# Layer 0 of a four-layer graph attention kernel: three of eight blocks in rounded parts instead of two

## The chip, the cores and the metric

The kernel runs on one core of a Trainium2 chip. The metric is the device time of one execution in microseconds (us); lower is better. TensorE (PE) multiplies matrices and loads its stationary operand beside that (PEld), VectorE (DVE), ScalarE (ACT) and GpSimd (POOL) work elementwise, SyncE (SP) issues transfers. Each engine takes its own list of instructions in order and waits on semaphores that other engines raise.

## The reference, cut to what matters

The input is x, 8192 rows of 128 numbers, and adj, an 8192 x 8192 matrix of 0 and 1 as int32 (268 MB). Four attention layers follow each other; after each one the result is added to x and every row is normalised. Layer 0, which the change touches, is

```
h1 = h @ a[:d];  h2 = h @ a[d:]
e = leaky_relu(h1 + h2.T, negative_slope=0.01)
attention = softmax(where(adj > 0, e, NEG_BIG), axis=1)
x = layernorm(x + attention @ h)
```

Layers 1 to 3 have the same form with a weight matrix ahead of it and other slopes.

## The kernel before, in words

The exponential of a leaky relu of a sum is, up to a factor, the maximum of a row term and a column term. So the unnormalised weights of 128 neighbours (a "block" k) against 512 target rows are made by one DVE instruction, max(row term, column term) times the mask bit (`step`, line 1372). TensorE multiplies the block's 128 x 128 values with these weights and adds up over all blocks. A superblock is 512 target rows: 16 superblocks s, each over 64 blocks. The 64 blocks come in four parts m of 16 blocks.

Layer 0 also reads adj. Each part's mask comes as four pieces t (1 MB of int32 each, `load_piece`, SP, line 383). A piece is turned into bytes in `bytes_in`: piece 0 by DVE (`compare_piece`, line 1169), pieces 1 to 3 by ACT with a steep sigmoid (`squash_piece`, line 581). PE then turns the bytes (`turn_piece`, four transposes, line 926) into one of two PSUM banks, ACT copies them into the mask buffer (`keep_piece`, line 595), and SP writes the part's mask to DRAM for the later layers. While part m is multiplied, the pieces of part m + 1 are turned and kept and pieces of part m + 2 are squashed. `turn_piece` of piece t waits until piece t - 2 is kept. DVE may start on the blocks of a part once all four of its pieces are kept.

A block is multiplied in one of two ways (ORDER0, F8, OCT). A full block is one fp32 matmul (line 1046; the profile shows two records for it). A rounded block, a "split", is three fp32r matmuls: ACT rounds the weights (`high_weights0`, line 808), POOL subtracts for the remainder (`low_weights0`, line 494), PE multiplies the rounded weights with the rounded values and with the values' remainder (two matmuls, line 1040), and, after the next full block, the weights' remainder with the rounded values (`low_pass`, line 1015). Of eight blocks two are splits, at every fourth position. The rounded weights have HALVES0 buffers; the buffer of split n is free again when the remainder pass of split n - HALVES0 is done.

All of it is one hand-written order per engine. In ACT's list the part m of a superblock is (`superblock0` of ACT, from line 811): keep 0, high 1, keep 1, squash 1, keep 2, high 2, keep 3, squash 2, high 3, squash 3, high 0 of the next part. The sums of the superblock before are copied out at the head of part 0 (`keep_sums`), PE turns them there (`natural_sums`), DVE's tail makes the row moments in part 1, POOL raises them to a power (`norm`), and ACT writes the normalised rows at the end of part 1 (`normalise`: four activations, a wait for them, and a DMA issue). The next superblock's row term is made at the end of part 0 (`exp_w` and `high_diag`, then `low_diag`); an exponential makes ACT load another table, and the next squash loads the sigmoid's again. PE spreads the row term in part 2 (`spread_w`).

SP's list is, for each part: four loads, each once the piece ahead of it in its buffer is squashed; then a wait until the part's four pieces are kept; then the write of the mask.

Of the kernel before, what the change touches and what calls it, by code (L numbers as in the profile page):

```python
# [8 lines left out]
TILES = 4  # L9
# [2 lines left out]
PB = 2 * CHUNKS  # L12
PCOLS = PB * P
RING = 8
SPLITS0 = 4
HALVES0 = 2
SLOTS0 = 2
OCT = 8
F8 = 6
ORDER0 = [0, 1, 2, 6, 3, 4, 5, 7]  # L20
QB = 4
QUADS = PB // QB
OCTS = PB // OCT
S8 = OCT - F8
PF = OCTS * F8
PS = OCTS * S8
THIRDS = [0, 3, 6, 9, 12]
SIXTHS = [0, 1, 2, 3, 4]
LAYERS = 4
AHEAD = 1  # L30
JOIN = 26
# [1 line left out]
COMPARED = 1  # L33
# [11 lines left out]
ACT = mybir.ActivationFunctionType  # L45
# [18 lines left out]
def gat4(nc, x, adj, a0, w1, b1, a1, w2, b2, a2, w3, a3, out):  # L64
# [3 lines left out]
    PARTS = NB // PB  # L68
# [5 lines left out]
    with ExitStack() as ctx:  # L74
# [22 lines left out]
        wcol = sb("wcol", [P, NB], F32)  # L97
        w_diag = sb("w_diag", [P, 2, TILES, P], F32R)
        w_rows = sb("w_rows", [P, W], F32)
        w_high = sb("w_high", [P, NB], F32R)  # L100
# [148 lines left out]
        w_high_made = sem("w_high_made")  # L249
# [185 lines left out]
        def _(pool):  # L435
# [68 lines left out]
            def superblock0(s, first, last):  # L504
                for m in range(PARTS):
                    for j in range(PS):
                        if first and j == PS - 1 and m + 1 < PARTS:
                            low_values0(m + 1)
                        low_weights0(s, PS * m + j)
                        if m == 0 and j == PS - 1 and not last:  # L510
                            low_w(s + 1, bass.ds(TILES * (s + 1), TILES))
                        if m == 1 and j == PS - 1 and not first:
                            norm(0, s - 1)
                        if m == 2 and j == 1 and not first:
                            add_new(0, s - 1)

            def superblock(l, s, first):
# [36 lines left out]
        def _(act):  # L554
# [61 lines left out]
            def exp_w(s):  # L616

                w = wcol[:, bass.ds(TILES * s, TILES)]
                act.wait_ge(w_asked, s + 1)

                act.sem_inc(act_waited, 1)
                nc.scalar.activation(w, w, ACT.Exp, scale=1.0 - SLOPE[0]).then_inc(w_made, 1)
                act.wait_ge(w_made, s + 1)

            def line_w(l, s):

# [18 lines left out]

            def high_diag(l, s):

                if l == 0:
                    exp_w(s)
                    nc.scalar.activation(w_high[:, bass.ds(TILES * s, TILES)], wcol[:, bass.ds(TILES * s, TILES)],  # L650
                                         ACT.Copy).then_inc(w_high_made, 1)
                if not (isinstance(s, int) and w_count(l, s) == 0):

                    act.wait_ge(w_spread, w_count(l, s))
                act.sem_inc(act_waited, 1)
                for t in range(TILES):
                    nc.scalar.activation(w_diag[:, 0, t, :], ident[:, :], ACT.Identity,
                                         scale=wcol[:, bass.ds(TILES * s + t, 1)])
# [35 lines left out]
            def between(l):  # L694
                if l:

                    act.wait_ge(x_kept, 16 * (l * S + 1))
                else:
                    act.wait_ge(half_made, 1)
                    for t in range(OPENED):  # L700
                        squash_piece(0, 0, t)
                act.wait_ge(exponents_made, l + 1)
                if l == 0:
                    nc.scalar.activation(ccols[0][:, :], ccols[0][:, :], ACT.Exp)
                nc.scalar.activation(vcol[:, :], vcol[:, :], ACT.Exp).then_inc(exps_made, 1)
                act.wait_ge(exps_made, l + 1)
                if l in HAS_S:
                    high_diag(l, 0)
                if l == 0:
                    for t in range(OPENED):  # L710
                        keep_piece(0, 0, t)
                if l in HAS_S:
                    low_diag(l, 0)
                if l == 0:
                    for t in range(OPENED, TILES):
                        keep_piece(0, 0, t)
                    v = vcol[:, :].rearrange("p (o b) -> p o b", b=OCT)
                    nc.scalar.activation(y0[:, :, DL].rearrange("p (o b) -> p o b", b=F8), v[:, :, 0:F8],
                                         ACT.Copy).then_inc(y0_tagged, 1)
                    act.wait_ge(lcol_made, 1)  # L720
                    for j in range(QUADS):
                        raw_value0(0, j)
                    act.wait_ge(mean_summed, 1)
                    nc.scalar.activation(mean[:, :], mean_sums(0), ACT.Copy, scale=1.0 / N).then_inc(mean_kept, 1)
                    for t in range(COMPARED, TILES):
                        squash_piece(0, 1, t)
                    return
                for q in range(S if l == 1 else AHEAD):
                    high_values(l, q)
                lay_rows(l)  # L730
# [80 lines left out]
            def superblock0(s, first, last):  # L811

                if first:
                    high_weights0(s, 0, 0)
                for m in range(PARTS):
                    end = m == PARTS - 1

                    def squash_next(t):
                        if m + 2 < PARTS or not last:
                            squash_piece(s if m + 2 < PARTS else s + 1, (m + 2) % PARTS, t)  # L820

                    if m == 0 and not first:
                        keep_sums(0, s - 1)
                    for t in range(TILES):
                        if t in (1, 3):
                            high_weights0(s, m, (t + 1) // 2)
                        if not end or not last:
                            keep_piece(s if not end else s + 1, (m + 1) % PARTS, t)
                        if first and not end:
                            if m == 0:  # L830
                                for k in fulls_of(t):
                                    done = value0(1, k, y0[:, full0_of(1, k), 0:DL])
                                done.then_inc(y0_more, 1)
                            raw_value0(m + 1, t)
                        if t == 1:
                            squash_next(1)
                    squash_next(2)
                    high_weights0(s, m, 3)
                    squash_next(3)
                    if m == 0 and not last:  # L840
                        high_diag(0, s + 1)
                    if not end or not last:
                        high_weights0(s if not end else s + 1, (m + 1) % PARTS, 0)
                    if m == 0 and not last:
                        low_diag(0, s + 1)
                    if m == 1 and not first:
                        normalise(0, s - 1)

            def tail(l, s):

# [56 lines left out]
        def _(pe):  # L907
# [100 lines left out]
            def superblock0(s, first, last):  # L1008
# [11 lines left out]
                for m in range(PARTS):  # L1020
                    end = m == PARTS - 1
# [8 lines left out]
                    for c in range(CHUNKS):  # L1030
                        opens, ends = m + c == 0, end and c == CHUNKS - 1
                        for b in range(2):
                            k = at0(c, b)
                            if is_split0(k):
                                n = split0_of(m, k)
                                if first and n % PS == 0:
                                    pe.wait_ge(y0_low, m + 1)
                                pe.wait_ge(high0_made, split0_count(s, n + 1))
                                for part in range(2):
                                    pe.matmul(to, y0_r[:, n, part, :], high0[:, n % HALVES0, :], start=False,  # L1040
                                              stop=False, skip_group_check=True)
                                owed = n
                            else:
                                f = full0_of(m, k)
                                pe.wait_ge(full0_made, full0_count(s, f + 1))
                                pe.matmul(to, y0[:, f, :], full0[:, f % RING, :], start=opens and b == 0, stop=False,  # L1046
                                          skip_group_check=True).then_inc(full0_free, 1)
                                if owed is not None:
                                    low_pass(owed, False)
                                    owed = None  # L1050
                        if first and CHUNKS * m + c in (4, 10, 16, 22):
                            next(constants, None)
                        if c < TILES and (not end or not last):
                            turn_piece(s if not end else s + 1, (m + 1) % PARTS, c)
                        if m == 0 and c == 1 and not first:
                            natural_sums(0, s - 1)
                        if m == 2 and c == 5 and not last:
# [477 lines left out]
```

## Time and profile before

| what | value |
|---|---|
| median of 3 runs | 3194.52 us (3192.53 to 3194.57) |
| the profiled execution's own time | 3197.45 us |
| its span, first to last instruction | 3195.6 us |
| mean granted TensorE clock | 0.991 |
| busy: PE, DVE, ACT, POOL | 98%, 94%, 50%, 59% |
| layer 0's superblocks 1 to 15 | 112 to 1012 us |

Layer 0 takes about the first third of the span. A busy PE is the sum of stretches in which a matmul was in flight; in the timeline a matmul's shown length runs into the next one, so what one costs is read from start to start.

### The profile page before, as it was taken

How to read it: one execution, taken by the hardware profiler on the slowest of the kernel's cores; microseconds unless marked ns; L12 is line 12 of the kernel's file. 1: busy time of each engine (PE TensorE's matmuls, PEld its weight loads, DVE VectorE, ACT ScalarE, POOL GpSimd, SP SyncE). 2: the span in 40 equal slices, each digit the busy share in tenths (PEclk: the TensorE clock that was granted, in tenths of full speed). 3: DMA queues.
4: the chain of work that ended last, by engine and by line, in shares of the span. 5: the costliest groups of instructions: out<-in, count | busy, mean ns of one | idle time of the engine just before them, and what ended most of it. 6: DMA issues, size and time to landing. Idle time of an engine off the chain costs nothing.

```text
span 3195.6 us, 46562 instructions
## 1 busy us (share of the span) xinstructions
PE 3121.0 (98%) x11171; PEld 1968.0 (62%) x11171; DVE 3016.3 (94%) x6620; ACT 1602.2 (50%) x2584; POOL 1875.6 (59%) x1536
## 2 busy tenths in 40 slices
PE   7999999999997999999899999999999999999998
PEld 4555555555554788888466666666655666666665
DVE  7999999999997999999999999999999999999998
ACT  6778778778774300000644444444454444444443
POOL 2333433433433212222888888888887888888886
PEclk9999999999998999999999999999999999999999
DMA  8888988988984344443232322323222323232230
GB/s 319 350 359 345 361 355 341 360 356 340 361 356 180 125 152 150 147 152 142 74 104 89 101 90 89 97 83 102 86 82 80 92 88 102 89 102 89 89 96 29
DMA packets 107566, 567.40 MB, mean 178 GB/s; under 512 B 26704, under 2 KB 27856, under 8 KB 41936
## 3 DMA queue, kind: packets, MB, share of 16 engines
q1 hardware_dynamic: 75840, 541.10, 45.7%
q10 hardware_dynamic: 31632, 25.37, 2.4%
q14 instruction: 74, 0.61, 0.1%
q8 instruction: 20, 0.33, 0.0%
HBM read 482.48 MB, written 71.36 MB: 173 GB/s over the span
## 4 chain that ended last, share of the span: by engine, by line
PE 67%; POOL 15%; issue 12%; DVE 5%; ACT 1%; DMA 0%; POOLq 0%; DVEq 0%; ACTq 0%
PE ps L1046 20%; PE ps L1106 14%; POOL split_lo L476 13%; PE ps L1112 13%; PE ps L1040 4%; PE ps L1121 3%; PE ps L1092 3%; PE ps L1122 3%; PE ps L926 3%; PE ps L1015 2%; DVE split L1372 1%; PE ps L1081 1%; DVE bits_r L1369 1%; DVE full L1372 1%; POOL xsums L464 1%
## 5 line engine op out<-in xcount | busy, mean ns | idle before, releaser
L476 POOL TENSOR_TENSOR split_lo<-split,split_hi 128x512 fp32r<-128x512 f32 x1024 | 1292.8, 1296 | 272.3 <-ACT split_hi L865 270.8
L1112 PE MATMUL ps<-full,y_full 128*128 128x512 f32 x2048 | 1050.3, 594 | 10.1 <-DVE full L1372 10.1
L865 ACT ACTIVATE split_hi<-split 128x512 fp32r<-128x512 f32 x1024 | 620.8, 628 | 744.3 <-DVE split L1372 692.6
L1372 DVE SCALAR_TENSOR_TENSOR full<-ps,ccol,mask 128x512 f32<-128x512 f32 x1280 | 920.4, 745 | 30.1 <-PE ps L965 4.6
L1092 PE MATMUL ps<-split_lo,y_split_r 128*128 128x512 f32 x1024 | 794.5, 776 | 3.1 <-POOL split_lo L476 3.1
L1046 PE MATMUL ps<-full,y 128*128 128x512 f32 x1536 | 763.8, 594 | 2.4 <-DVE full L1372 2.4
L494 POOL TENSOR_TENSOR low<-split,high 128x512 fp32r<-128x512 f32 x256 | 327.6, 1280 | 557.0 <-ACT high L808 557.0
L1372 DVE SCALAR_TENSOR_TENSOR split<-ps,ccol,mask 128x512 f32<-128x512 f32 x768 | 571.1, 744 | 0.0
L1106 PE MATMUL ps<-bits_r,y_r 128*128 128x512 f32 x2048 | 473.1, 392 | 8.9 <-POOL y_r L484 5.3
L1112 PEld LDWEIGHTS ps<-full,y_full 128*128 128x128 f32 x2048 | 382.3, 189 | 102.1 <-DVE full L1372 12.8
L1106 PEld LDWEIGHTS ps<-bits_r,y_r 128*128 128x128 f32 x2048 | 384.1, 189 | 91.3 <-POOL y_r L484 9.5
L1121 PE MATMUL ps<-split_hi,y_split_r 128*128 128x512 f32 x1024 | 421.5, 412 | 4.3 <-POOL y_split_r L488 3.2
L1122 PE MATMUL ps<-split_hi,y_split_r 128*128 128x512 f32 x1024 | 403.3, 394 | 0.0
L581 ACT ACTIVATE bytes_in<-adj_in,half 128x2048 uint8<-128x2048 int32 x191 | 380.7, 1995 | 8.5 <-DMA adj_in<-in_adj_dram 8.0
L1372 DVE SCALAR_TENSOR_TENSOR full<-ps,ccol,mask_b 128x512 f32<-128x512 f32 x512 | 381.2, 745 | 0.0
L1372 DVE SCALAR_TENSOR_TENSOR split<-ps,ccol,mask_b 128x512 f32<-128x512 f32 x512 | 381.0, 744 | 0.0
L1046 PEld LDWEIGHTS ps<-full,y 128*128 128x128 f32 x1536 | 271.9, 190 | 150.6 <-issue 101.3
L1092 PEld LDWEIGHTS ps<-split_lo,y_split_r 128*128 128x128 f32 x1024 | 194.0, 189 | 257.0 <-issue 176.0
L1121 PEld LDWEIGHTS ps<-split_hi,y_split_r 128*128 128x128 f32 x1024 | 194.7, 190 | 253.0 <-issue 188.6
L448 POOL TENSOR_TENSOR rstd<-spread,power 128x4 f32<-128x4 f32 x64 | 69.1, 1080 | 337.1 <-DVE minus L1432 337.1
L1040 PE MATMUL ps<-high,y_r 128*128 128x512 f32 x512 | 261.2, 591 | 5.8 <-ACT high L808 5.8
L777 ACT ACTIVATE aggr<-ps 128x512 f32 (+1 forms) x64 | 38.2, 597 | 407.2 <-PE ps L1106 235.5
(146 smaller groups left out, 2928.9 us busy)
## 6 DMA issues: line engine op xcount, KB each, us to landing
adj_in<-in_adj_dram SPq DMA_DIRECT2D x256, 1024.0 KB, 8.6
mask<-mask_scratch SPq DMA_DIRECT2D x96, 1024.0 KB, 4.9
mask_b<-mask_scratch SPq DMA_DIRECT2D x96, 1024.0 KB, 4.8
mask_scratch<-mask SPq DMA_DIRECT2D x64, 1024.0 KB, 4.3
X<-Xnew ACTq DMA_DIRECT2D x48, 256.0 KB, 4.1
w_rows<-w_line ACTq DMA_DIRECT2D x30, 256.0 KB, 5.6
X<-in_x_dram SPq DMA_DIRECT2D x4, 1024.0 KB, 11.4
out_dram<-Xnew ACTq DMA_DIRECT2D x16, 256.0 KB, 2.0
```

The lines of the kernel that those rows point to most:

```text
L476: nc.gpsimd.tensor_tensor(split_lo[:, c % RING, :], split[:, c % RING, :], split_hi[:, c % RING, :].bitcast(F32), ALU.subtract).then_inc(l ...
L494: nc.gpsimd.tensor_tensor(low0[:, n % HALVES0, :], split0[:, n % SPLITS0, :], high0[:, n % HALVES0, :].bitcast(F32), ALU.subtract).then_in ...
L581: nc.scalar.activation(bytes_in[:, t, :], adj_in[:, t, :], ACT.Sigmoid, bias=half[:, :], scale=STEEP)\
L865: nc.scalar.activation(split_hi[:, c % RING, :], split[:, c % RING, :], ACT.Copy)\
L1040: pe.matmul(to, y0_r[:, n, part, :], high0[:, n % HALVES0, :], start=False, stop=False, skip_group_check=True)
L1046: pe.matmul(to, y0[:, f, :], full0[:, f % RING, :], start=opens and b == 0, stop=False, skip_group_check=True).then_inc(full0_free, 1)
L1092: pe.matmul(to, y_split_r[:, c, 0, :], split_lo[:, c % RING, :], start=False, stop=c == NC - 1, skip_group_check=True).then_inc(split_free, 1)
L1106: mm = pe.matmul(to, y1_r[:, 2 * c + b, part, :], bits_r[:, c % RING, b, :], start=opens and b + part == 0, stop=ends and b + part == 2, s ...
L1112: pe.matmul(to, y_full[:, c, :], full[:, c % RING, :], start=opens, stop=False, skip_group_check=True).then_inc(full_free, 1)
L1121: pe.matmul(to, y_split_r[:, c, 0, :], high, start=False, stop=False, skip_group_check=True)
L1122: pe.matmul(to, y_split_r[:, c, 1, :], high, start=False, stop=False, skip_group_check=True)
L1372: done = nc.vector.scalar_tensor_tensor(weights, rows.rearrange("p (t i) -> p t i", t=TILES), ccols[l % 2][:, bass.ds(PB * m + k, 1)], bit ...
```

## The change

Three of eight blocks are splits (F8 = 5), at positions 2, 5 and 7 of each eight; there are six buffers for the weights of splits and three for their rounded parts. The pieces are turned after positions 0, 2, 3 and 5 of a part, not after 1, 3, 5 and 7. ACT's list for a part becomes: squash 3 (of part m + 1, which used to stand one part earlier), high 1, keep_sums (part 0), keep 0, keep 1, high 2, keep 2, keep 3, normalise (part 2), squash 1, high 3, high 4, squash 2, high 5, high 0 of the next part, exp_w (part 0), both halves of the diagonal (part 1). POOL's `low_w` moves into part 1 and `add_new` into part 3.

```diff
-SPLITS0 = 4
-HALVES0 = 2
+SPLITS0 = 6
+HALVES0 = 3
-F8 = 6
-ORDER0 = [0, 1, 2, 6, 3, 4, 5, 7]
+F8 = 5
+TURNED = [0, 2, 3, 5]
+ORDER0 = [0, 1, 5, 2, 3, 6, 4, 7]
-THIRDS = [0, 3, 6, 9, 12]
-SIXTHS = [0, 1, 2, 3, 4]
+THIRDS = [0, 3, 6, 8, 10]
+SIXTHS = [0, 2, 4, 5, 6]
...
-                        if m == 0 and j == PS - 1 and not last:
+                        if m == 1 and j == 1 and not last:
                             low_w(s + 1, bass.ds(TILES * (s + 1), TILES))
...
-                        if m == 2 and j == 1 and not first:
+                        if m == 3 and j == 1 and not first:
                             add_new(0, s - 1)
...
-                    for t in range(COMPARED, TILES):
+                    for t in range(COMPARED, TILES - 1):
                         squash_piece(0, 1, t)
...
+                    squash_next(3, 1)
+                    high_weights0(s, m, 1)
+                    if m == 0 and not first:
+                        keep_sums(0, s - 1)
+                    keep_next(0)
+                    keep_next(1)
+                    high_weights0(s, m, 2)
+                    keep_next(2)
+                    keep_next(3)
+                    if m == 2 and not first:
+                        normalise(0, s - 1)
+                    squash_next(1)
+                    high_weights0(s, m, 3)
+                    high_weights0(s, m, 4)
                     squash_next(2)
-                    high_weights0(s, m, 3)
-                    squash_next(3)
-                    if m == 0 and not last:
-                        high_diag(0, s + 1)
+                    high_weights0(s, m, 5)
                     if not end or not last:
                         high_weights0(s if not end else s + 1, (m + 1) % PARTS, 0)
                     if m == 0 and not last:
-                        low_diag(0, s + 1)
-                    if m == 1 and not first:
-                        normalise(0, s - 1)
+                        exp_w(s + 1)
+                    if m == 1 and not last:
+                        make_diag(0, s + 1)
...
+                            if 2 * c + b in TURNED and (not end or not last):
+                                turn_piece(s if not end else s + 1, (m + 1) % PARTS, TURNED.index(2 * c + b))
-                        if c < TILES and (not end or not last):
-                            turn_piece(s if not end else s + 1, (m + 1) % PARTS, c)
```

## Rows read from the trace of the kernel before

**Rows 1.** The page, part 1: busy us, share, instructions of each engine.

```profile
PE 3121.0 (98%) x11171; PEld 1968.0 (62%) x11171; DVE 3016.3 (94%) x6620; ACT 1602.2 (50%) x2584; POOL 1875.6 (59%) x1536
```

**Rows 2.** Windows, nine superblocks: PE, PEld, DVE, ACT, POOL busy; clock; DMA share; GB/s.

```profile
332.50:874.80 542.30, 542.30 (x1929) 309.19 (x1928) 500.15 (x965) 432.69 (x551) 207.61 (x181) 1.00 0.88 353
```

**Rows 3.** Line 965 (spread_w), 300 to 900: ns min/median/max, first and last start.

```profile
L965 PE MATMUL ps<-w_diag,ones_r x20: 390/392/394, 332.7 to 875.0; 128*128 128x512 f32 x20
```

**Rows 4.** DMA issues, 332.5 to 874.8: count, KB each, median us to landing.

```profile
adj_in<-in_adj_dram SPq DMA_DIRECT2D x145, 1024.0 KB, 8.4
```

**Rows 5.** Timeline of PE: start us, length us, line, names, count.

```profile
411.77 1.88 PE L1046 MATMUL ps<-full,y 128*128 128x512 f32 x4
413.48 0.60 PE L926 MATMUL ps<-ident,bytes_in 128*128 128x128 f32 x4
413.92 1.02 PE L1046 MATMUL ps<-full,y 128*128 128x512 f32 x2
414.38 1.03 PE L1040 MATMUL ps<-high,y_r 128*128 128x512 f32 x2
415.25 0.60 PE L926 MATMUL ps<-ident,bytes_in 128*128 128x128 f32 x4
```

**Rows 6.** Timeline, from turning piece 3 to a high, PE and ACT.

```profile
404.56 0.60 PE L926 MATMUL ps<-ident,bytes_in 128*128 128x128 f32 x4
...
405.19 0.60 ACT L595 ACTIVATE mask<-ps 128x512 f32<-128x512 f32 x1 [0.64 <-PE ps L926]
405.69 1.99 ACT L581 ACTIVATE bytes_in<-adj_in,half 128x2048 uint8<-128x2048 int32 x1
407.58 0.62 ACT L808 ACTIVATE high<-split 128x512 fp32r<-128x512 f32 x1
```

**Rows 7.** Timeline of ACT in layer 2: one normalisation and what follows it.

```profile
2018.20 1.63 ACT L792 ACTIVATE Xnew<-Z,shift,rstd 128x128 f32<-128x128 f32 x4
2019.96 0.50 ACTq L797 DMA_DIRECT2D X<-Xnew  x1
2020.63 2.42 ACT L865 ACTIVATE split_hi<-split 128x512 fp32r<-128x512 f32 x4 [0.79 <-ACT Xnew L792]
```

**Rows 8.** Timeline in superblock 0: PE waits for a late high.

```profile
58.34 0.61 ACT L808 ACTIVATE high<-split 128x512 fp32r<-128x512 f32 x1
59.01 0.74 PE L1040 MATMUL ps<-high,y_r 128*128 128x512 f32 x2 [1.14 <-ACT high L808]
...
59.59 1.02 PE L1046 MATMUL ps<-full,y 128*128 128x512 f32 x2
```

**Rows 9.** Timeline of ACT: the row term's exponential (with its table load), then the diagonal's first half.

```profile
425.38 1.28 ACT L622 ACT_TABLE_LOAD   x1
...
427.11 1.28 ACT L657 ACTIVATE w_diag<-ident,wcol 128x128 fp32r<-128x128 f32 x4
```

**Rows 10.** PE's longer waits (timeline), and the clock behind them (windows, columns of rows 2).

```profile
44.93 1.19 PE L1040 MATMUL ps<-high,y_r 128*128 128x512 f32 x2 [2.68 <-ACT high L808]
...
44.00:46.00 2.00, 1.07 (x3) 0.80 (x4) 2.00 (x5) 2.00 (x6) 1.14 (x1) 0.64 1.01 410
46.00:48.00 2.00, 2.00 (x8) 1.44 (x6) 1.36 (x3) 2.00 (x6) 0.74 (x2) 0.50 1.01 426
...
1540.68 1.12 PE L1112 MATMUL ps<-full,y_full 128*128 128x512 f32 x2 [1.85 <-DVE full L1372]
...
1540.00:1542.00 2.00, 1.32 (x3) 0.49 (x3) 2.00 (x6) 0.63 (x1) 0.61 (x1) 1.00 0.89 373
```

**Rows 11.** By line and form: busy us, mean ns; layer 0 thrice, then layers 2-3.

```profile
L1372 DVE SCALAR_TENSOR_TENSOR full<-ps,ccol,mask 128x512 f32<-128x512 f32 x434 | 303.5, 742 | 1.3
L1194 DVE SCALAR_TENSOR_TENSOR G<-X,arows 128x128 f32<-128x128 f32 x36 | 23.6, 656 | 0.0
L494 POOL TENSOR_TENSOR low<-split,high 128x512 fp32r<-128x512 f32 x145 | 185.4, 1278 | 312.5 <-ACT high L808 312.5
...
L1372 DVE SCALAR_TENSOR_TENSOR full<-ps,ccol,mask 128x512 f32<-128x512 f32 x495 | 370.4, 748 | 23.9 <-PE ps L965 4.6
```

More of the change, by code:

```diff
@@ L623, in exp_w @@
                 act.wait_ge(w_made, s + 1)
+                nc.scalar.activation(w_high[:, bass.ds(TILES * s, TILES)], w, ACT.Copy).then_inc(w_high_made, 1)
             def line_w(l, s):
@@ L646, in high_diag @@
             def high_diag(l, s):
[L648 to L651, printed above, removed]
                 if not (isinstance(s, int) and w_count(l, s) == 0):
@@ L707, in between @@
                 if l in HAS_S:
+                    exp_w(0)
                     high_diag(l, 0)
@@ L816, in superblock0, with squash_next, keep_next @@
                     end = m == PARTS - 1
[L818 to L826, printed above, removed]
+                    def squash_next(t, ahead=2):
+                        if m + ahead < PARTS or not last:
+                            squash_piece(s if m + ahead < PARTS else s + 1, (m + ahead) % PARTS, t)
+                    def keep_next(t):
                         if not end or not last:
@@ L834, in superblock0 @@
                             raw_value0(m + 1, t)
-                        if t == 1:
-                            squash_next(1)
+                    squash_next(3, 1)
[12 more added lines that the diff above has]
+                    high_weights0(s, m, 4)
                     squash_next(2)
-                    high_weights0(s, m, 3)
-                    squash_next(3)
-                    if m == 0 and not last:
-                        high_diag(0, s + 1)
+                    high_weights0(s, m, 5)
                     if not end or not last:
```

## The prediction, made before the changed kernel was run

> **What bounds the kernel now.** I read the page's busy shares first: PE 98%, DVE 94%, too close to decide [rows 1]. So I took the stage that changes by itself, nine superblocks of layer 0 in one window: PE is busy in all of its 542.3 us, DVE in 500.2, ACT in 432.7, POOL in 207.6 [rows 2]. PE never waits there; it is the bound, and each of the others has slack. One line per superblock gives the period: from 332.7 to 875.0 us is nine, 60.26 us each [rows 3]. Then I read the timeline of PE from start to start, as the shown lengths overlap [rows 5]:
> - two full blocks (four records) take 413.48 - 411.77 = 1.71 us, so one takes 0.86;
> - the transposes of a piece take 0.44;
> - a full block and a pair of rounded matmuls take 415.25 - 413.92 = 1.33, so the pair takes 0.47 and one 0.235. A split (three) is 0.70.
>
> As a test: 48 x 0.86 + 16 x 0.70 + 16 x 0.44 + 0.9 (the turned sums 0.44, the spread row term 0.47) = 60.4 against 60.26.
>
> **The change part by part.**
>
> *More splits.* Eight of 48 full blocks become splits: 8 x (0.86 - 0.70) = 1.28 us of PE less per superblock, 20.5 over 16. PE's bare sum becomes 59.1. This term is near certain, from 18 to 23 by the reading of those rows.
>
> *ACT's list against PE's: part 2.* Everything else that costs lies here. In the new order PE turns piece 3 behind position 5. From the end of that until it wants high 3 (position 10) it has three full blocks, two remainder passes and one pair: 3 x 0.86 + 4 x 0.235 = 3.52 us. In that time ACT has to keep piece 3, squash piece 1 and round high 3, in this order. Rows 6 have the same three in a row: the transposes start at 404.56 and end 0.44 later at 405.00, keep begins at 405.19, squash at 405.69, high at 407.58 and ends at 408.20. That is 3.20 us. A late high costs a little more than its lateness: the high that ended at 58.95 let the pair begin at 59.01 and the next full block at 59.59, 0.64 behind its end where a pair on time takes 0.47; so 0.17 on top [rows 8]. The bare list just fits: 3.20 + 0.17 against 3.52, 0.15 to spare.
>
> In part 2 the normalisation stands between keep 3 and squash 1. Its price is not its four activations (1.63) alone: ACT then waits for their end and issues the DMA, and the next activation begins 2020.63 - 2018.20 = 2.43 us behind its start [rows 7]. High 3 is 2.43 - 0.15 = 2.28 us late in part 2 of superblocks 1 to 15. No lead of ACT helps, since keep 3 can't start before the transposes end. Queued behind it on ACT are squash 1, highs 3 to 5 and squash 2; PE waits for high 3, and POOL's remainder 3, 1.28 us [rows 11], follows in time. Bounds: 1.48 if the DMA issue doesn't hold ACT up (1.63 - 0.15), 2.43 if there is nothing to spare. I take 2.28, as the 2.43 is one whole row. Before, the normalisation ended part 1 and what followed it waited for PE anyway.
>
> *Part 1.* Part 0 ends with the exponential, and the next squash reloads its table: 425.38 to 427.11 is 1.73, then another load of 1.28 [rows 9]. I laid ACT's list against PE's positions, a squash at 1.89 from start to start, a high 0.52, a keep 0.50 [rows 6]. In part 0 keep 3 begins 0.2 behind four full blocks, two pairs, one remainder pass, four pieces' transposes and the turned sums (6.8), at 7.0 us of that part; the list's last high ends at 13.5, the exponential at 15.2 and the table load at 16.5. Part 0 ends on PE at 14.8. Squash 3 then ends its slot at 18.4, high 1 at 18.95, keep 0 is done at 19.55. The transposes of piece 2 want it behind three full blocks, a pair, two remainder passes and two pieces' transposes (4.4), at 14.75 + 4.4 = 19.15. They come 0.4 late, 0.55 with the restart; bounds 0 and 1.0. The diagonal (twice four activations of 1.28 together [rows 9], 2.4 with the overlap) at the end of part 1 leaves ACT 1 us late, which squash 3 and the waits for the turned pieces of part 2 absorb. Parts 3 and 0 don't wait.
>
> The Trainium skill, "ScalarE: Activation LUTs", section "What ACT_TABLE_LOAD costs", has about 2.66 us for a switch of table sets, 1.28 of it the load and the rest a drain. The rows agree on the load alone, since the exponential starts with the 1.28 of the load behind the last squash. By the skill's figure part 1's wait would be up to 2.8 us longer, as an estimate some 40 us in all; the measured rows decide.
>
> *Superblock 0* has no normalisation, but ACT there also makes values, two more rounded ones per part, in the same stretch between keep 3 and high 3. Some 1.3 us late in three parts, against 1.28 saved and one squash less ahead of the loop: +2, from -1 to +8.
>
> *The clock.* A wait of 2.28 us may cost twice. Behind a wait of 2.68 us the granted clock read 0.64 and 0.50 (1.2 GHz) in the next two stretches of 2 us, which cost 0.72 + 1.0 = 1.7 us of full speed; behind one of 1.85 it stayed at 1.00 [rows 10]. 2.28 is halfway, so I let half of 15 waits pay 1.6: +12, from 0 to 25.
>
> *What costs nothing.* The eight added highs and remainders are ACT's and POOL's, 4.2 and 10.3 us per superblock, in slack of 12 and 37 [rows 2]. The larger buffers and earlier turned pieces only let DVE start sooner. `low_w`, `add_new` and `norm` keep their instructions; each is made at least a part ahead of its reader (the diagonal, the next normalisation), and on POOL the remainder behind each is due over 2 us later. If that cover were gone it would be 1.3 us per superblock at most. On SP the load of piece 3 now waits for the squash at a part's head: it goes out up to 4 us into the part, lands 8.4 later [rows 4] and is wanted at 14.5 or later; the mask write behind it waits for keep 3 anyway, at 7. If it were late, ACT would stand at a part's head and the 1 us of slack in parts 2 and 3 would go first.
>
> *The sum.* Superblocks 1 to 14: 2.28 + 0.55 - 1.28 = +1.55 each, 22. Superblock 15 has no next exponential: 2.28 - 1.28 = +1. Superblock 0: +2. Clock: +12. Together +37 on the profiled 3197.45, whose span of 3195.6 is all that changes. The median of the runs is 2.9 below that execution; the same +37 on 3194.52 gives 3231, and I say 3230.
>
> **The rivals.**
> 1. *ACT's order never bites.* High 3 comes in time, PE stays full, and the whole 20.5 is won: 3174. For it: PE has no wait at all in layer 0 now, and ACT is idle a fifth of the time [rows 2]. Against it: the 5.63 us chain behind the turned piece 3 stands in 3.52 whatever idle time ACT has elsewhere. It would need a normalisation below 1.4 us. Chance 0.08.
> 2. *A wash.* The DMA issue runs beside the next squash (late by 1.48), part 1 doesn't wait, the clock holds: 15 x 1.48 + 2 - 19.2 (superblock 0's share is in the 2) = +5, 3199. For it: in layer 0 what followed the issue was waiting for PE, so its hold shows only in layer 2 [rows 7]. Chance 0.10, half of it inside the noise.
> 3. *The clock falls in every superblock*, or parts 0, 1 and 3 also lose their 0.15 to spare: 25 of clock in place of 12, +50, 3245. Chance 0.25.
> 4. *DVE becomes the bound*, through POOL. POOL gets half again as much work, 10.3 us per superblock. The score on DVE averages 0.656 us with a quarter of the columns of the masked product at 0.742 [rows 11], so it waits at times. If each added POOL operation stopped DVE for its whole length, DVE would need 55.6 + 10.3 = 65.9 per superblock, 16 x 5.6 = 90 us more than before: 3284. Against it: DVE's main operation, which reads PSUM, takes 742 ns here and 748 in layers 2 and 3 [rows 11], which hold most of POOL's 1875.6 us [rows 1]. Only scores, tails and compares are open to it; a few tenths of a us each stay inside what PE's new waits leave free. The Trainium skill ("SBUF — State Buffer", section "SBUF: two separate sides") has the mechanism: DVE and GpSimd share a port pair as an exclusive lock, for DVE operations with two SBUF inputs or in a two-port mode. By that rule the masked product is free of it, and the trace agrees. Chance 0.03.
> 5. *The change doesn't do what it says*: part 2's order is undone by some wait I misplaced. It falls into 1 and 2.
>
> **How the numbers follow.** My forecast, late high 3 with the clock falling about half the time: 0.54; with rivals 3 (0.25) and 4 (0.03), the slower side of rival 2 (0.05): slower by over 0.2%, 0.87. Within 0.2% (6.4 us, about what this measurement can tell): 0.05, the rest of rival 2. Faster: 0.08. The forecast's own range is +14 (no fall of clock, no wait in part 1) to +50. The range to hold 8 in 10 takes in most of rival 3: 3204 to 3248; below it lie rivals 1 and 2, above it a low clock everywhere with the longer bounds.
>
> **What would show it.** In the changed trace PE should wait some 15 times about 2.3 us for ACT's high (line of `high_weights0`) in part 2, 12 us behind the part's start, and about 14 times half a us for ACT's mask copy in part 1. The superblock's period should be near 61.8, plus what the clock takes; DVE should show more idle time than before, and layers 1 to 3 should take the same time. If PE has no idle time between 120 and 1000 us and the period is 59.1, the step on part 2 is wrong. If the waits are there but the clock reads 1.00, only the clock's term is. If the waits of PE name DVE, rival 4 was right.

## The result, and the profile after

The changed kernel takes 3269.11 us (median, 3266.74 to 3271.14) against 3194.18 for the kernel before: a ratio of 1.0233, 95% interval 1.022 to 1.0245. It is 75 us slower. Forecast were 36 us slower, with a range that ended at 3248. The direction and the main wait were right, the size was half of what it should have been.

The page of the changed kernel, part 1, answers [rows 1]; the window of nine superblocks answers [rows 2] (PE, PEld, DVE, ACT, POOL busy; clock; DMA share; GB/s); the line of `spread_w` answers [rows 3] (ns min/median/max, first and last start).

```profile
PE 3134.8 (96%) x11299; PEld 1997.0 (61%) x11299; DVE 3064.6 (94%) x6616; ACT 1666.4 (51%) x2718; POOL 2028.4 (62%) x1664
...
359.10:942.00 582.90, 550.56 (x2001) 325.82 (x2000) 530.44 (x964) 466.69 (x622) 307.99 (x253) 0.98 0.84 328
...
L970 PE MATMUL ps<-w_diag,ones_r x20: 392/628/632, 359.5 to 942.4; 128*128 128x512 f32 x20
```

A superblock now takes (942.4 - 359.5) / 9 = 64.77 us where it took 60.26. PE, which was busy in every microsecond of that stretch, is idle in 32 of 583, and its granted clock is 0.98. The median of 628 ns for the spread row term against 392 before says where the clock is low: in part 2, where `spread_w` stands.

Where the 72.8 us of span went, by the start of the first superblock's copied sums (112.19 before, 120.55 after) and the turned sums at layer 0's end (1012.77 before, 1084.11 after): superblock 0 took 8.4 more, superblocks 1 to 15 together 63.0, all the rest 1.4.

The waits of PE from 120 to 1070 us, in total, times, longest:

```profile
PE ps L1045 <- ACT high L807: 28.9, 14, 2.1
PE ps L931 <- ACT mask L596: 21.6, 28, 1.2
```

The first line is the forecast wait for high 3, fourteen records of 2.1 us, one each in superblocks 1 to 14. Superblock 15, for which the forecast had it too, has none: ACT has no pieces of a next superblock to squash there. The second line has 28 where 14 were forecast: besides the one in part 1 (0.4 us) there is a longer one in part 2. The timeline of the end of part 1 and of part 2 shows both and what lies ahead of them (start us, length us, engine, line; in brackets the idle time and who ended it):

```profile
407.56 0.63 ACT L807 ACTIVATE high<-split 128x512 fp32r<-128x512 f32 x1 [1.53 <-DVE split L1377]
408.10 1.26 ACT L655 ACTIVATE w_diag<-ident,wcol 128x128 fp32r<-128x128 f32 x4
409.27 1.27 ACT L663 ACTIVATE w_diag<-ident,w_low 128x128 fp32r<-128x128 f32 x4
410.44 1.99 ACT L582 ACTIVATE bytes_in<-adj_in,half 128x2048 uint8<-128x2048 int32 x1
...
412.86 1.06 ACT L596 ACTIVATE mask<-ps 128x512 f32<-128x512 f32 x2
...
415.94 0.60 ACT L596 ACTIVATE mask<-ps 128x512 f32<-128x512 f32 x1 [1.02 <-PE ps L931]
416.44 1.64 ACT L791 ACTIVATE Xnew<-Z,shift,rstd 128x128 f32<-128x128 f32 x4
418.18 0.50 ACTq L796 DMA_DIRECT2D X<-Xnew  x1
418.89 2.00 ACT L582 ACTIVATE bytes_in<-adj_in,half 128x2048 uint8<-128x2048 int32 x1 [0.82 <-ACT Xnew L791]
420.80 1.13 ACT L807 ACTIVATE high<-split 128x512 fp32r<-128x512 f32 x2
...
413.48 0.66 PE L931 MATMUL ps<-ident,bytes_in 128*128 128x128 f32 x4 [1.12 <-ACT mask L596]
...
421.47 1.14 PE L1045 MATMUL ps<-high,y_r 128*128 128x512 f32 x2 [2.06 <-ACT high L807]
```

Read it from the top. ACT stands 1.53 us before DVE's first split of part 2 (it wants high 0 of that part), then makes the diagonal and squash 3, so keep 0 comes at 412.86 and PE, which wanted to turn piece 2, waits 1.12. Later the normalisation holds ACT from 416.44 to 418.89, 2.45 us against 2.43 in [rows 7], and high 3 is late by what it holds.

The wait of ACT for DVE's splits, in nine superblocks (total, times, longest):

```profile
ACT high L807 <- DVE split L1377: 15.9, 12, 1.5
```

The clock behind the wait for high 3, in windows of 2 us (columns as above):

```profile
418.00:420.00 2.00, 1.40 (x4) 0.38 (x2) 2.00 (x4) 1.18 (x2) 0.00 (x0) 1.00 1.08 406
420.00:422.00 2.00, 0.53 (x2) 0.44 (x3) 2.00 (x6) 2.00 (x4) 0.51 (x1) 0.90 0.83 252
422.00:424.00 2.00, 2.00 (x5) 0.98 (x3) 2.00 (x4) 2.00 (x2) 2.00 (x2) 0.50 0.98 404
424.00:426.00 2.00, 2.00 (x7) 1.25 (x5) 1.13 (x4) 1.51 (x3) 1.63 (x3) 0.75 1.04 433
```

It falls to 1.2 GHz near the end of the wait and is back about 425. The trace has such a stretch in 12 of the 14 superblocks that have the wait; the forecast had put it in half of 15. What one costs can be read from the copied sums (line 776), which begin at 120.55, 183.98 and 248.79: superblock 1 has no such stretch and takes 63.4 us, as does superblock 7; those with one take 64.8 to 65.0. That is about 1.6 us for a fall, the price that the forecast had used.

DVE and POOL by line and form in nine superblocks answer [rows 11] (busy us, mean ns); the last line is a row of the kernel before, for the first step of the normalisation:

```profile
L1377 DVE SCALAR_TENSOR_TENSOR full<-ps,ccol,mask 128x512 f32<-128x512 f32 x360 | 258.9, 742 | 16.0 <-PE ps L1051 14.0
L1199 DVE SCALAR_TENSOR_TENSOR G<-X,arows 128x128 f32<-128x128 f32 x36 | 31.2, 867 | 0.0
L1401 DVE SCALAR_TENSOR_TENSOR G<-mean,flag,X 128x128 f32<-128x128 f32 x36 | 21.9, 666 | 0.0
L1436 DVE TENSOR_SCALAR spread<-mv 128x4 f32<-128x4 f32 x9 | 8.0, 892 | 0.3
L495 POOL TENSOR_TENSOR low<-split,high 128x512 fp32r<-128x512 f32 x217 | 286.7, 1335 | 274.2 <-ACT high L807 273.8
...
L1396 DVE SCALAR_TENSOR_TENSOR G<-mean,flag,X 128x128 f32<-128x128 f32 x36 | 10.2, 347 | 0.0
```

The masked product, which reads PSUM and SBUF, is as fast as before (742 ns). The operations with two tensors in SBUF are not: the scores went from 656 to 867 ns, the normalisation's first step from 347 to 666. One small operation of the tail, `spread`, went from 171 to 892. The tail's statistics, which read one tensor in SBUF, kept theirs (280 ns before, 278 now). DVE is busy 58.9 us per superblock where it was 55.6.

### The profile page after: what moved, and what is told of

It reads as the page before. It is cut to its first block, busy times and chain, and to the rows that moved or that the text cites. A ratio compares the mean times of both kernels' runs of the same rounds, so it can differ in the third digit from the quotient of the medians.

```text
span 3268.4 us, 47482 instructions
## 1 busy us (share of the span) xinstructions
PE 3134.8 (96%) x11299; PEld 1997.0 (61%) x11299; DVE 3064.6 (94%) x6616; ACT 1666.4 (51%) x2718; POOL 2028.4 (62%) x1664
## 4 chain that ended last, share of the span: by engine, by line
PE 45%; DVE 20%; issue 17%; POOL 14%; ACT 4%; ACTq 1%; DMA 0%; POOLq 0%; DVEq 0%
PE ps L1111 14%; POOL split_lo L477 12%; PE ps L1117 12%; DVE full L1377 6%; DVE split L1377 5%; PE ps L1051 4%; PE ps L1126 3%; PE ps L1097 3%; PE ps L1127 3%; DVE bytes_in L1174 2%; PE ps L1045 2%; DVE G L1199 1%; PE ps L931 1%; DVE G L1401 1%; ACT Xnew L791 1%
## 5 line engine op out<-in xcount | busy, mean ns | idle before, releaser
L1377 DVE SCALAR_TENSOR_TENSOR full<-ps,ccol,mask 128x512 f32<-128x512 f32 x1152 | 841.5, 744 | 48.4 <-PE ps L1051 21.1
L495 POOL TENSOR_TENSOR low<-split,high 128x512 fp32r<-128x512 f32 x384 | 506.4, 1332 | 490.2 <-ACT high L807 489.5
L1051 PE MATMUL ps<-full,y 128*128 128x512 f32 x1280 | 671.3, 607 | 2.1 <-DVE full L1377 2.1
L1377 DVE SCALAR_TENSOR_TENSOR split<-ps,ccol,mask 128x512 f32<-128x512 f32 x896 | 664.4, 742 | 0.5
L1045 PE MATMUL ps<-high,y_r 128*128 128x512 f32 x768 | 334.0, 516 | 36.6 <-ACT high L807 36.6
L1020 PE MATMUL ps<-low,y_r 128*128 128x512 f32 x384 | 291.7, 760 | 0.2
L1045 PEld LDWEIGHTS ps<-high,y_r 128*128 128x128 f32 x768 | 145.5, 192 | 205.2 <-issue 125.3
```

The costliest lines, as they stand in the source:

```text
L495: nc.gpsimd.tensor_tensor(low0[:, n % HALVES0, :], split0[:, n % SPLITS0, :], high0[:, n % HALVES0, :].bitcast(F32), ALU.subtract).then_in ...
L1377: done = nc.vector.scalar_tensor_tensor(weights, rows.rearrange("p (t i) -> p t i", t=TILES), ccols[l % 2][:, bass.ds(PB * m + k, 1)], bit ...
```

## The experiments

All kernels below start from the changed one, but for one that says so. In the code, words in brackets stand for lines that are told and not shown. The first four went together, to tell the parts of the 4.5 us per superblock from each other.

**The normalisation behind high 5.**

```
                     keep_next(3)
-                    if m == 2 and not first:
-                        normalise(0, s - 1)
                     squash_next(1)
                     high_weights0(s, m, 3)
                     high_weights0(s, m, 4)
+                    (in part 2:) high_weights0(s, m, 5); normalise(0, s - 1); squash_next(2)
```

> Part 2's order alone is changed: squash 1, highs 3, 4 and 5 stand ahead of the normalisation, squash 2 behind it. Theory (the normalisation in front of high 3 makes PE wait 2.06 us, and this wait brings the clock down once per superblock, 1.6 us more): both go, 15 x 3.8 = 57 us less than the changed kernel, about 3212. Rival A (the clock falls because of the many waits together, not this one): only 15 x 2.2 = 33 less, 3236, and the clock still falls once per superblock. Rival B (DVE, slowed by POOL, is close behind): the wait moves elsewhere, less than 15 us gained, above 3254.

Measured: 3213.09 us, ratio to the kernel before 1.0056 (1.0039 to 1.0073): 56 us less than the changed kernel. The line of `spread_w` and the waits of PE from 125 to 1000 us:

```profile
L973 PE MATMUL ps<-w_diag,ones_r x22: 387/392/397, 344.0 to 954.6; 128*128 128x512 f32 x22
...
PE ps L934 <- ACT mask L596: 21.5, 28, 1.2
```

The wait for the high is gone, no superblock has a low clock any more (392 ns), and the waits for the mask copies are unchanged. The period is (954.6 - 344.0) / 10 = 61.06, 3.71 less. Rivals A and B of this expectation fall.

**The diagonal ahead of high 0 of part 2.**

```
                     high_weights0(s, m, 5)
+                    if m == 1 and not last:
+                        make_diag(0, s + 1)
                     if not end or not last:
                         high_weights0(s if not end else s + 1, (m + 1) % PARTS, 0)
...
-                    if m == 1 and not last:
-                        make_diag(0, s + 1)
```

> Part 1's order alone is changed: the diagonal stands ahead of high 0 of part 2 on ACT, so ACT makes it while DVE is still at the first split of part 2. Theory (ACT reaches part 2 late because it stood 1.5 us before DVE's late split, and PE then waits 1.1 us for keep 0 in part 2): this wait goes, 14 x 1.3 = 18 us less than the changed kernel, 3251; the wait for high 3 and the clock's falls stay. Rival (ACT's list is simply too long there, DVE's split is no matter): PE's wait in part 2 stays at 1 us and the time within 5 us of 3269.

Measured: 3235.17 us, ratio 1.013 (1.0113 to 1.0146), 34 less than the changed kernel. PE's waits from 125 to 1000 us:

```profile
PE ps L1045 <- ACT high L807: 28.9, 14, 2.1
PE ps L931 <- ACT mask L596: 5.7, 14, 0.5
```

The longer wait for keep 0 is gone and so is ACT's wait for DVE's split, 15.9 us in the changed kernel's window of nine superblocks and no longer listed in the same window here: ACT had stood in line for a split that it did not need yet. So the wait in part 2 came through DVE's lateness, as the theory has it. A superblock without a fall of the clock takes 62.05 us in place of 63.4, so this wait cost 1.3 us with its restart. The gain is 16 us larger than expected, and most of that is the clock's: with the same wait of 2.1 us for high 3 it now falls in 5 superblocks, not in 12, seven falls of 1.6 us less. Here the theory's "the clock's falls stay" is wrong. The rest lies behind layer 0, where the traces of these kernels differ among themselves by some 7 us.

**Half of POOL's remainder.** From superblock 1 on POOL subtracts only columns 0 to 255 of each remainder; the rest is left out.

```
+                k = slice(0, W if isinstance(s, int) and s == 0 else W // 2)
-                nc.gpsimd.tensor_tensor(low0[:, n % HALVES0, :], split0[:, n % SPLITS0, :],
+                nc.gpsimd.tensor_tensor(low0[:, n % HALVES0, k], split0[:, n % SPLITS0, k],
```

> POOL subtracts only half of the columns of each remainder in layer 0 from superblock 1 on; the other half of the remainder is left out (old values stand there). Everything else is the changed kernel. Theory (POOL's added work blocks DVE's operations with two SBUF inputs, which makes DVE's first split of part 2 late, and with it ACT and PE): the normalisation's first step on DVE falls from 666 ns back towards 350, the scores from 867 towards 650, ACT's wait for that split goes, PE's wait in part 2 for keep 0 goes, some 15 to 20 us less than the changed kernel, 3250; PE still waits 2.1 us for high 3. Rival (DVE is late by its own work, not by POOL): the two DVE means stay and the time is within 5 us of 3269.

Measured: 3234.03 us, ratio 1.0123 (1.0106 to 1.014), 35 less than the changed kernel. DVE by line and form, then PE's waits:

```profile
L1200 DVE SCALAR_TENSOR_TENSOR G<-X,arows 128x128 f32<-128x128 f32 x40 | 22.1, 554 | 0.0
L1402 DVE SCALAR_TENSOR_TENSOR G<-mean,flag,X 128x128 f32<-128x128 f32 x40 | 11.3, 346 | 0.0
L1437 DVE TENSOR_SCALAR spread<-mv 128x4 f32<-128x4 f32 x9 | 2.4, 270 | 0.3
...
PE ps L1046 <- ACT high L808: 28.9, 14, 2.1
PE ps L932 <- ACT mask L597: 5.6, 14, 0.5
```

Nothing of DVE's own work was changed, and its normalisation is back at 346 ns, its scores at 554, below the kernel before. ACT no longer waits for a split in this stretch, and PE's longer wait in part 2 is gone. So it was POOL's remainders that made DVE late. The edit takes away more than the change had added: POOL's remainders take 17.5 us per superblock here, 20.6 in the kernel before and 31.9 in the changed one. But the two DVE means rise with them over all three kernels or stay: 554, 656 and 867 ns for the scores, 346, 347 and 666 for the normalisation. Two different edits, one on ACT's order and one on POOL's work, take the same wait away and give the same gain: it is one chain, POOL, DVE, ACT, PE. The clock falls in 3 superblocks here.

**A new order for ACT**, against all of these waits at once:

```
                     keep_next(2)
+                    if m != 1:
+                        high_weights0(s, m, 3)
                     keep_next(3)
                     (normalise in part 2, as before; squash 1; high 3 only in part 1; high 4)
-                    squash_next(2)
                     high_weights0(s, m, 5)
+                    squash_next(2)
+                    (exp_w or make_diag)
                     (high 0 of the next part)
-                    (exp_w or make_diag)
```

> ACT's list for a part in another order: high 3 ahead of keep 3 (in parts 0, 2 and 3; behind squash 1 in part 1), normalise in part 2 behind keep 3 as before, squash 1, highs 4 and 5, squash 2, then exponential or diagonal, and high 0 of the next part last. By the theory none of PE's waits on ACT is left but small ones: PE's bare sum of 59.1 us per superblock against 60.3 of the kernel before, 15 x 1.2 = 18 less than the kernel before, and superblock 0 some 4 us slower: about 3180. Rival (DVE becomes the bound, 58.9 us busy per superblock beside its waits for the kept pieces): 60 to 61 us per superblock, 3190 to 3210, with PE's waits naming DVE.

Measured: 3186.84 us, ratio 0.9975 (0.9966 to 0.9985): 8 us faster than the kernel before. The window of ten superblocks:

```profile
336.10:928.50 592.40, 592.40 (x2222) 356.54 (x2221) 571.23 (x1071) 517.68 (x692) 341.46 (x280) 1.00 0.91 359
```

PE is busy in all of it, the clock is at 1.00, and a superblock takes 59.24 us, 0.15 above the forecast's bare sum. DVE, at 57.1, is close behind and does not bound. The time is 7 us above what was expected. Superblocks 1 to 15 save 13.8 us where 18 were expected, as PE's work per superblock fell by 1.02 us and not by 1.2, and superblock 0, which ends at 117.58, is 5.4 slower than before where 4 were expected.

**The values of superblock 0 behind high 4.** This one starts from the new order.

```
                     high_weights0(s, m, 4)
+                    (in superblock 0: the values of the next part, no longer between the keeps)
                     high_weights0(s, m, 5)
```

> The kernel of the new order with one more edit, for superblock 0 alone: the values that ACT makes there stand behind high 4, and no longer between the kept pieces. Theory (superblock 0 lost its time because the values between the keeps hold up keep 3, for which DVE stood 5.6 us idle before part 1, and then ACT and PE before DVE's late splits): DVE's wait before part 1 falls to about 3 us, superblock 0 ends at 113 to 115 us in place of 117.6, and the time is 3 to 5 us below the new order's 3186.8. Rival (ACT's sum of work bounds superblock 0, whatever its order): it ends at 117 to 118 us and the time stays within 2 us.

Measured: 3182.67 us, ratio 0.996 (0.9946 to 0.9973). Timeline of DVE at the head of part 1, and of ACT at superblock 0's end:

```profile
51.20 1.23 DVE L1180 TENSOR_SCALAR bytes_in<-adj_in 128x2048 uint8<-128x2048 int32 x1 [2.69 <-ACT mask L596]
...
113.77 0.60 ACT L776 ACTIVATE aggr<-ps 128x512 f32 x1
```

DVE waits 2.7 us there, not 5.6 as in the new order, and superblock 0 ends 3.8 us sooner: the order was the cause of that, not ACT's sum. The trace shows it; in the whole time the intervals of this kernel and the last one overlap, so that it is the faster of the two isn't shown. Its median is the lowest of all, 0.4% below the kernel before.

**The DMA issue behind high 4**, from the changed kernel:

```
-                        normalise(0, s - 1)
+                        normalise(0, s - 1, False)
                     squash_next(1)
                     high_weights0(s, m, 3)
                     high_weights0(s, m, 4)
+                    (in part 2:) wait for x_new; issue the DMA
```

> The changed kernel, with the DMA issue of the normalised rows (and the wait for them) behind high 4 in part 2, so that only the four activations stand in front of squash 1. Theory (the wait for high 3 is the normalisation's whole hold of ACT, 2.4 us, of which the wait and the issue are 0.8): PE's wait for high 3 falls from 2.06 to about 1.25 us, 12 us less in all, and the clock falls less often, up to 20 us less beside that: 3237 to 3257. Rival (the issue runs beside the next squash and costs nothing): the wait stays at 2.06 and the time at 3269.

Measured: 3236.42 us, ratio 1.0122 (1.0106 to 1.0137), 33 less than the changed kernel and at the lower end of what was expected. PE's waits from 125 to 1000 us, and the line of `spread_w`:

```profile
PE ps L937 <- ACT mask L596: 21.4, 28, 1.2
PE ps L1051 <- ACT high L811: 15.8, 14, 1.1
...
L976 PE MATMUL ps<-w_diag,ones_r x22: 392/403/416, 350.8 to 975.4; 128*128 128x512 f32 x22
```

The wait for high 3 falls by 0.93 us to 1.13: the wait and the issue hold ACT, as forecast from a row of layer 2. The period is 62.46. The clock never falls in superblocks 1 to 15, though PE still waits twice for 1.1 us in each part 2.

## Why the prediction was wrong, point by point

The periods per superblock add up. The new order has 59.24, the kernel with the late normalisation 61.06, the one with the late issue 62.46, the changed kernel 64.77.

- *More splits*: right in kind, too large. Forecast 1.28 saved per superblock, 20.5 in all with bounds of 18 and 23; the kernel in which PE never waits shows 60.26 - 59.24 = 1.02, some 16 in all.
- *High 3 in part 2*: right, place and size, in 14 superblocks and not in 15. From 61.06 to 62.46 is 1.40 for a wait of 1.13 (with its restart); 0.93 more makes 2.33. Forecast 2.28. It is nearly half of the loss.
- *Part 1*: right. 0.4 of wait, forecast 0.4 and 0.55 with the restart.
- *"Leaves ACT 1 us late, which squash 3 and the waits for the turned pieces of part 2 absorb"*: the step that failed. The wait of 1.12 there, 1.3 with its restart, was forecast as nothing. The hand schedule had ACT's list against PE's, and let every split be there when ACT came to it. DVE's was not, 1.5 us. Behind that stands *"What costs nothing"*, which counted POOL's added 10.3 us against POOL's slack alone. Rival 4 had the right mechanism, POOL stopping DVE, but judged it by whether DVE becomes the bound. It never did; it came late once, at the end of its longest part, to an engine that stands in line. By the Trainium skill ("SBUF — State Buffer", section "SBUF: two separate sides") DVE operations with two SBUF inputs, or in a two-port mode, take turns with GpSimd on a shared port pair, each holding it for a whole instruction. The trace agrees on both sides: the masked product, with one input in PSUM, kept its 742 ns, and the scores and the normalisation's first step, with two in SBUF, paid.
- *The clock*: right that it falls, wrong how often. The term was 0.8 per superblock (half of 1.6); from 64.77 to 61.06 is 3.71, less 2.33 for the wait, 1.38 for the clock. It fell in 12 superblocks, which is 19 us at 1.6 each where 12 were forecast.
- *Superblock 0*: +8.4 against +2, whose range ended at 8. The values between the keeps were priced for high 3 only, not for keep 3, on which DVE's start in part 1 hangs; moving them gave 3.8 us in the new order. That doesn't account for the whole: DVE stood there 4.4 us in the kernel before too, and 5.1 in the changed one. PE's mean granted clock from 20 to 100 us was 0.83 in this trace, against 0.91 before and in the new order. How much of the 6 us each has stays open.

So of the miss of 36 us on the span (72.8 against 37), some 18 are the unforeseen wait in part 2 (14 x 1.3), 7 the clock, 6 superblock 0 and 4 the smaller saving of the splits. Superblock 15, without a late high 3, gives 2 back: it took 56.7 us where it had taken 58.0, and 1 more was forecast. The rest, about 3, is small terms, 1.4 of it outside of layer 0.

Rivals 1 and 2 were wrong as told: the waits did not vanish and nothing ran beside them. Rival 1's gain of 20.5 us isn't reached by the kernel whose ACT order fits either: it has 8. Rival 3 had most of the clock (25 us for it, measured 19) but not the wait in part 2. Rival 4's 3284 lies nearest to the measured time, by luck: it had DVE as the bound with 10.3 us more per superblock, where DVE's busy time rose by 3.3 and PE's waits name ACT.

## What to carry to other kernels

When work moves to an engine with slack, look at who shares something with that engine, and ask whether it comes late anywhere to a queue that is served in order, not whether it becomes the bound. In an in-order list, put an instruction whose input comes late behind the ones that are ready, and one that others wait for ahead of the long ones: the same work in another order went from 2.3% slower to 0.25% faster (interval 0.15 to 0.34%). And lay the critical stretch out as two chains from one event, as with the turned piece 3 here: that gave the 2.3 us to within 0.1.

## What the runs showed of the hardware that was not expected

The same wait of PE, 2.1 us once per superblock, brought the clock down in 12 of the 14 superblocks that have it in the changed kernel (period 64.8 us, with a wait of 1.1 us eight us ahead of it), in 5 of 14 with the diagonal moved (62.6 us, without that) and in 3 of 14 with half of the remainder (62.3 us, without it too); two waits of 1.1 us per superblock brought it down in none. In the changed kernel the falls come one period apart with one superblock left out, in the second every third superblock, in the third every fourth. So a fall is not a matter of the wait's length alone, and in a loop it can settle into nearly every round. What sets the spacing was not tried.

POOL pays too: its remainder took 1335 ns where it had taken 1278.
